# Path-weight chunks moved between stages, radial order changed, ten warming matmuls

### Which function is being tuned?

```python
# layer 0: N = 128, D = 512, H = 8 heads
xn = layer_norm(x, ln1_w, ln1_b)
q, k, v = jnp.split(xn @ w_in.T + b_in, 3, axis=-1)
attn = jax.nn.softmax(q @ k / sqrt(64) + add_mask)          # mask: edges and the diagonal
x = x + (attn @ v) @ w_out.T + b_out
x = x + jax.nn.relu(layer_norm(x, ln2_w, ln2_b) @ w1.T + b1) @ w2.T + b2   # 512 -> 2048 -> 512
# layer 1: E = 4096 edges, MUL = 128
x0, x1 = lin_irreps(node_feats, W_up0, W_up1)
h = edge_feats                                              # 4096 x 8
for W in (W_mlp1, W_mlp2, W_mlp3):
    h = SILU_2MOM * jax.nn.silu(h @ W / sqrt(W.shape[0]))   # 4096 x 64
w1, w2, w3, w4 = jnp.split(h @ W_mlp4 / 8, 4, axis=-1)      # tpw: 4096 x 512
s0, s1 = x0[sender], x1[sender]
p1, p2, p3 = w1 * s0 * y0, w2 * s0 * y1, w3 * s1 * y0
p4 = w4 * einsum('eum,em->eu', s1, y1) / SQRT3
msg = segment_sum([p1, p4, p2, p3], receiver)
```

### Which lines change?

The tables of stages shift: four chunks instead of two stand ahead of the transposes of the probabilities, four instead of six in the feed-forward stage, and chunks 30 and 31 behind the first two gathers, whose matmuls with `xup_hi` no longer wait for `xup_lo`. Chunk 30 is copied out by ScalarE, not VectorE. The second radial layer runs in one piece ahead of the transposes of the normed input, on TensorE and ScalarE. Ten warming matmuls instead of twelve open the kernel. The products of chunks 30 and 31 with `y0` stand in the message loop.

```diff
--- before.py
+++ after.py
@@ -28,18 +28,20 @@
-T_SOFT, T_PROBT, T_ATTN, T_PROJ, T_NORM2, T_MLP, T_DOWN, T_NORM3, T_LIFT = 2, 4, 6, 8, 15, 17, 23, 27, 28
-DOWN_AT = (4, 6, 8, 10, 12, 14)
+T_SOFT, T_PROBT, T_ATTN, T_PROJ, T_NORM2, T_MLP, T_DOWN, T_NORM3, T_LIFT = 4, 6, 8, 10, 17, 19, 23, 27, 28
+DOWN_AT = (5, 8, 11, 14)
+T_GATHER = 30
+Y0_LATE_AT = (9, 15)
 POOL_OH = 10
 Y0_POOL = 5
-WARM = 12
+WARM = 10
 UNROLL = 4
 PATH_SCALE = SILU_2MOM * HID ** -0.5
 LAG = 3
 FEAT_ROWS = 32 * (SB - 1) + 2 * RB
 
 
-BANK = [4 + p % 4 if p < T_MLP else 5 + (p - T_MLP) % 3 if p < T_DOWN else (5, 6, 7, 4)[(p - T_DOWN) % 4]
+BANK = [4 + p % 4 if p < T_MLP else 5 + (p - T_MLP) % 3 if p < T_DOWN else (5, 6, 7, 4, 5, 4, 5, 6, 7)[p - T_DOWN]
         for p in range(EC)]
 
 
@@ -226,7 +228,7 @@
             sem(n) for n in ("up_mm", "up_act", "up_lo", "down_step", "down_mm", "res_ready"))
         w2_rounded, w2_split = sem("w2_rounded"), sem("w2_split")
 
-        lift_mm, lift_ready = sem("lift_mm"), sem("lift_ready")
+        lift_mm, xup_hi_ready, lift_ready = sem("lift_mm"), sem("xup_hi_ready"), sem("lift_ready")
         gsel_ready, ysel_ready, split_pool = sem("gsel_ready"), sem("ysel_ready"), sem("split_pool")
         y0_in, y0_pool = sem("y0_in"), sem("y0_pool")
         t0_ready, ac_ready, ac_rounded, ac_left = sem("t0_ready"), sem("ac_ready"), sem("ac_rounded"), sem("ac_left")
@@ -243,7 +245,7 @@
         out_ready = [sem(f"out_ready_{g}") for g in range(2)]
 
 
-        by_dve = (24, 27, 30)
+        by_dve = (24, 27)
 
 
         y0_on_the_way = tuple(p for p in by_dve if p >= T_DOWN)
@@ -435,11 +437,10 @@
                                    bias=cols[:, b + j:b + j + 1]).then_inc(hT_act, 1)
 
             radial(0, range(SB))
-            radial(1, (0, 1))
+            radial(1, range(SB))
             act.wait_ge(in_cols, 16)
             act.wait_ge(hT_ready, 1)
             xn_out(C_LN1W, C_LN1B)
-            radial(1, (2, 3))
             radial(2, range(SB))
             act.preload_act_table(ACT.Exp)
 
@@ -514,10 +515,11 @@
             act.wait_ge(onehots, 2 * EC - POOL_OH)
             act.wait_ge(onehots_pool, POOL_OH)
             weigh(0, 0, True)
-            tpw_out(range(T_NORM3, EC))
+            tpw_out(range(T_NORM3, T_GATHER))
+            weigh(1, 1, True)
             first_product(0, 0)
-            weigh(1, 1, True)
             first_product(1, 1)
+            tpw_out(range(T_GATHER, EC))
             for k in range(2, UNROLL):
                 rounded(k - 2, k - 2)
                 first_product(k, k)
@@ -738,10 +740,10 @@
             link(dve.tensor_scalar(nscale[:, :], rstd[:, :], MUL ** -0.5, None, ALU.mult))
             tpw_out(range(T_NORM3, T_LIFT))
             dve.wait_ge(lift_mm, 1)
-            link(dve.tensor_scalar(xup_hi[:, :], P[2][:, :], nscale[:, :], None, ALU.mult))
+            dve.tensor_scalar(xup_hi[:, :], P[2][:, :], nscale[:, :], None, ALU.mult).then_inc(xup_hi_ready, 1)
+            dve.wait_ge(xup_hi_ready, 1)
             dve.scalar_tensor_tensor(out=xup_lo[:, :], in0=P[2][:, :], scalar=nscale[:, :], in1=xup_hi[:, :],
                                      op0=ALU.mult, op1=ALU.subtract).then_inc(lift_ready, 1)
-            tpw_out(range(T_LIFT, EC))
 
             def messages(c, k, first):
 
@@ -763,17 +765,18 @@
                 dve.tensor_tensor(p[:, 5, :], dot, w[:, 3, :], ALU.mult).then_inc(prod_ready, 1)
 
             dve.wait_ge(y0_in, UNROLL)
-            dve.wait_ge(*taken(EC - 1))
+            dve.wait_ge(*taken(T_GATHER - 1))
             for k in range(UNROLL):
                 messages(k, k, True)
-            for p in y0_late:
-                times_y0(p)
-
             dve.wait_ge(tpw_dve, len(by_dve))
-            dve.wait_ge(y0_in, EC - len(y0_by_pool) - len(y0_on_the_way))
+            dve.wait_ge(y0_in, T_DOWN)
             dve.wait_ge(y0_pool, len(y0_by_pool))
             for c in range(UNROLL, EC):
+                if c == min(y0_late):
+                    dve.wait_ge(y0_in, T_DOWN + len(y0_late))
                 messages(c, c % UNROLL, False)
+                if c in Y0_LATE_AT:
+                    times_y0(y0_late[Y0_LATE_AT.index(c)])
             dve.wait_ge(scattered, EC)
             for g in range(2):
                 dve.tensor_copy(msg[:, 2 * g:2 * g + 2, :],
@@ -893,11 +896,10 @@
             pe.wait_ge(in_feat, 16)
             radial(0, range(SB))
             pe.wait_ge(in_wm, 16)
-            radial(1, range(2))
+            radial(1, range(SB))
             pe.wait_ge(consts_ready, 4)
             pe.wait_ge(h_ready, 2)
             transposes(blocks(zn), 4, two_banks, hT_ready)
-            radial(1, range(2, SB))
             radial(2, range(SB))
 
             pe.wait_ge(in_wqk, 16)
@@ -1011,16 +1013,27 @@
             for j in range(4):
                 last = pe.matmul(P[2][:, j * 128:(j + 1) * 128], hT[:, j, :], wup[:, min(j, 1), :], start=True, stop=True)
             last.then_inc(lift_mm, 1)
-            paths(range(T_LIFT, EC))
-            pe.wait_ge(lift_ready, 1)
-
-            def gather(c, k, first):
+            paths(range(T_LIFT, T_GATHER))
+
+            def selector(c):
+                return gsel[c // (EC // 2)][:, c % (EC // 2), :]
+
+            def gather_hi(c, k, first):
                 pe.wait_ge(gsel_ready, c + 1)
                 if not first:
                     pe.wait_ge(prod_ready, c - UNROLL + 1)
-                sel = gsel[c // (EC // 2)][:, c % (EC // 2), :]
-                pe.matmul(P[k][:, :], sel, xup_hi[:, :], start=True, stop=False)
-                pe.matmul(P[k][:, :], sel, xup_lo[:, :], start=False, stop=True).then_inc(gathered, 1)
+                pe.matmul(P[k][:, :], selector(c), xup_hi[:, :], start=True, stop=False)
+
+            def gather_lo(c, k):
+                pe.matmul(P[k][:, :], selector(c), xup_lo[:, :], start=False, stop=True).then_inc(gathered, 1)
+
+            pe.wait_ge(xup_hi_ready, 1)
+            for c in range(2):
+                gather_hi(c, c, True)
+            pe.wait_ge(lift_ready, 1)
+            for c in range(2):
+                gather_lo(c, c)
+            paths(range(T_GATHER, EC))
 
             def scatter(c, k):
 
@@ -1042,12 +1055,13 @@
                           skip_group_check=True).then_inc(scattered, 1)
 
 
-            for c in range(EC + LAG):
+            for c in range(2, EC + LAG):
                 if c == LAG:
                     pe.wait_ge(tpw_dve, len(by_dve))
                     pe.wait_ge(tpw_act, EC - len(by_dve))
                 if c < EC:
-                    gather(c, c % UNROLL, c < UNROLL)
+                    gather_hi(c, c % UNROLL, c < UNROLL)
+                    gather_lo(c, c % UNROLL)
                 if c >= LAG:
                     scatter(c - LAG, (c - LAG) % UNROLL)
 
```

### Where does the old version spend its time?

The page is one execution under the profiler, slowest core; times in us unless marked ns, Lnnn a source line. Parts: engine busy times, 40 slices in busy tenths (PEclk is TensorE's granted clock), DMA queues, the critical chain, the costliest instruction groups (busy, mean ns, idle before and its releaser), DMA issues.

```text
span 171.1 us, 2944 instructions
## 1 busy us (share of the span) xinstructions
PE 161.2 (94%) x939; PEld 123.6 (72%) x939; DVE 131.5 (77%) x386; ACT 121.1 (71%) x316; POOL 96.6 (56%) x104
## 2 busy tenths in 40 slices
PE   7899999799999999999699999999999988889993
PEld 2236995566799999977477777777777765789851
DVE  1699999864289878587999999989899727796441
ACT  3377981974898887647899999999999910377100
POOL 2197076051899999138486877676776741560010
PEclk9999999999999999999999999999999999999999
DMA  5799999799614000000000002894000000000001
GB/s 148 179 404 430 423 420 412 276 420 414 272 57 188 4 0 0 4 2 0 2 0 0 0 0 54 326 437 171 0 0 6 0 0 0 4 0 0 0 0 61
DMA packets 4108, 21.85 MB, mean 128 GB/s; under 512 B 717, under 2 KB 1485, under 8 KB 2174
## 3 DMA queue, kind: packets, MB, share of 16 engines
q1 hardware_dynamic: 3822, 21.26, 31.6%
q10 hardware_dynamic: 272, 0.42, 0.7%
HBM read 21.42 MB, written 0.26 MB: 127 GB/s over the span
## 4 chain that ended last, share of the span: by engine, by line
PE 74%; DVE 13%; ACT 5%; DMA 3%; POOL 2%; issue 1%; DVEq 0%; POOLq 0%
PE bank L1031 12%; PE bank L989 8%; PE bank L1041 4%; PE bank L1038 4%; PE bank L1033 4%; PE bank L1022 4%; PE bank L1023 4%; PE bank L971 4%; PE bank L876 4%; PE bank L877 3%; PE bank L972 3%; PE bank L973 3%; PE bank L858 3%; PE bank L1090 3%; DMA xs<-in_x 3%; PE bank L955 2%
## 5 line engine op out<-in xcount | busy, mean ns | idle before, releaser
L384 POOL TENSOR_TENSOR ac_lo<-prod,ac_hi 128x512 fp32r<-128x512 f32 x32 | 41.0, 1282 | 16.1 <-ACT ac_hi L511 16.1
L505 ACT ACTIVATE ysel<-oh,cols 128x128 f32<-128x128 f32 x96 | 31.3, 393 | 0.0
L1031 PE MATMUL bank<-ysel,prod 128*128 128x384 f32 x64 | 25.9, 486 | 0.9 <-DVE prod L763 0.9
L367 POOL TENSOR_SCALAR gsel<-src_i,iota_p 128x128 fp32r<-128x128 int32 x32 | 24.5, 786 | 0.0
L325 POOL TENSOR_TENSOR rstd<-ve,neghalf 128x1 f32<-128x1 f32 x6 | 4.0, 664 | 35.3 <-DVE ve L575 35.3
L414 ACT ACTIVATE tpw<-bank 128x512 f32<-128x512 f32 x29 | 15.7, 598 | 7.5 <-PE bank L877 7.4
L511 ACT ACTIVATE ac_hi<-prod 128x512 fp32r<-128x512 f32 x32 | 19.9, 621 | 0.8 <-DVE prod L760 0.7
L1033 PEld LDWEIGHTS bank<-oh,prod 128*128 128x128 f32 x64 | 12.1, 190 | 8.5
L760 DVE TENSOR_TENSOR prod<-bank,tpw 128x384 f32<-128x384 f32 x32 | 17.5, 546 | 0.0
L989 PE MATMUL bank<-hT,w 128*128 128x128 f32 x128 | 16.7, 276 | 0.0
L989 PEld LDWEIGHTS bank<-hT,w 128*128 128x128 f32 x128 | 15.9, 191 | 0.9 <-ACT hT L433 0.4
(11 more groups left out here) (172 smaller groups left out, 396.7 us busy)
## 6 DMA issues: line engine op xcount, KB each, us to landing
w<-in_w SPq DMA_DIRECT2D x8, 1024.0 KB, 17.3
l2w<-in_l2w SPq DMA_DIRECT2D x2, 2048.0 KB, 10.3
wqk<-in_wqk SPq DMA_DIRECT2D x1, 2048.0 KB, 8.2
src_i<-in_srow SPq DMA_DIRECT2D x2, 1024.0 KB, 9.4
wv<-in_wv SPq DMA_DIRECT2D x1, 1024.0 KB, 10.4
wout<-in_wout SPq DMA_DIRECT2D x1, 1024.0 KB, 13.8
brow<-in_brow SPq DMA_DIRECT2D x1, 768.0 KB, 12.0
feat_wm<-in_feat ACTq DMA_DIRECT2D x1, 280.0 KB, 4.6
```

Of the source, the lines that this page charges most:

```text
L367: pool.tensor_scalar(gsel[g][:, i, :], src_i[g][:, i * 128:(i + 1) * 128], iota_p[:, :], None, ALU.is_equal).then_inc(gsel_ready, 1)
L384: pool.tensor_tensor(ac_lo[b][:, :], prod[b][:, 1:5, :].rearrange("p q u -> p (q u)"), ac_hi[b][:, :], ALU.subtract).then_inc(ac_left, 1)
L505: last = act.activation(ysel[k][:, m, :], one, ACT.Copy, scale=y_of(c, m + 1))
L1031: pe.matmul(P[7][:, 0:384], p[:, 0, :], ysel[k][:, :, :].rearrange("p m n -> p (m n)"), start=first, stop=last, skip_group_check=True)
```

### How long did it take before?

| | |
|---|---|
| median of 3 runs | 172.91 us |
| profiled execution, its own time | 172.84 us |
| span of its trace | 171.1 us |
| granted TensorE clock | 1.00 |
| TensorE matmul busy | 161.2 us (94%) |
| VectorE, ScalarE, GpSimd busy | 131.5, 121.1, 96.6 us |
| chain of waits by engine | PE 74%, DVE 13%, ACT 5%, DMA 3%, POOL 2% |
| VectorE busy, 16.0 to 31.5 us | 15.03 of 15.50 us |
| TensorE matmul busy, 45.05 to 73.7 us | 28.65 of 28.65 us |
| TensorE matmul busy, 84.9 to 143.0 us | 57.58 of 58.10 us |

### What did the forecast say?

VectorE was taken to bound the kernel up to the softmax, TensorE from about 44 to 80 us and in the message loop. 0.5 + 0.9 + 1.0 - 0.94 + 0.1 = 1.6 us, cut to 1.3: 174.2 us, between 172.9 and 175.1.

### What happened to the run time?

Change in run time: +2.4%.

The changed kernel takes 177.03 us (median of 4 runs, 176.85 to 177.34) against 172.91 us: ratio 1.0245, 95% interval 1.0233 to 1.0257. The span of the trace went from 171.1 to 174.7 us, the profiled execution's own time from 172.84 to 176.85 us.

The account below looks back on a forecast made before the run.

Parts of the forecast that it names:

- Later transposes of the normed input: Ahead of the softmax: two more radial matmuls stand before these transposes, so they and VectorE come some 0.5 us later.
- Collision with GpSimd: Ahead of the softmax: VectorE waits out four GpSimd operations, not three, for about 0.9 us more.
- The lowered clock: At the softmax: no clock term; two more chunks were to fill the 0.95 us TensorE waits for probabilities.
- The wait for banks: At the softmax: chunks 4 and 5 need banks of chunks 0 and 1; second transposes and projection move about 1.0 us.
- The feed-forward stage: This TensorE-bound stage loses two chunks of two matmuls at 0.23 us: 0.94 us less.
- Behind the lift: The first product follows a weighting of about 1 us instead of ScalarE's 0.60 us copy: 0.1 us later.
- The sum: Whole kernel: terms give 1.6 us more, of which 1.3 is taken: 174.2 us; chance of slower 0.75.
- The way to the other side: Radial order hides wholly, bank wait shrinks to a few tenths, the 0.94 us stay: 172.3 us; chance of faster 0.15.

### Why the kernel became slower, and where the prediction failed

**The main cause.** The kernel takes 4.1 us more because the probabilities of the softmax are ready 1.9 us later, and because TensorE, which has nothing to do meanwhile, comes back at half its clock, which costs 1.6 us. The radial order does this, since it brings GpSimd's subtractions 1.1 us earlier, onto more of VectorE's, and ends TensorE's own work earlier: the kernel before with only this order and the ten warming matmuls took 175.99 us against 172.76, ratio 1.0208. With only the chunk tables and the new gathers it took 173.32 us, ratio 1.0035. The ten warming matmuls are not the cause: with twelve the changed kernel took 177.60 us and its clock still fell.

**Later transposes of the normed input: right.** The prediction had VectorE start `hT`, the first operation behind these transposes, 0.5 us later, since two more radial matmuls stand ahead; it was 0.57 us (10.96 to 11.53). Its own parts, 1.72 less 0.38 less 0.7, make 0.64 and not 0.5. Of the parts, the two warming matmuls left out brought the first radial matmul forward by 0.58 us (5.99 to 5.41), not 0.7.

**Collision with GpSimd: the mechanism was right, the term too small.** The prediction put 0.9 us for VectorE waiting out four GpSimd operations in place of three. From `hT` to the probabilities it lost 1.35 us (1.92 less 0.57). `w4lo`, the low half of the weights (0.69 to 1.75 us), and the first two low halves of the radial result (0.69 to 1.65) were slowed, 2.97 us in all; the last low half (1.66 to 0.69) and the mask (0.85 to 0.23) were freed, 1.59 us. So VectorE did meet four, but the new meetings cost about 1 us each, and of the two that went the mask's had cost only 0.62 us. With GpSimd's subtractions held back until VectorE had done its own, `w4lo` and the four low halves took 0.69 us each, which shows the cause; that kernel took 175.10 us. The Trainium skill, page "SBUF — State Buffer", section "SBUF: two separate sides", says that VectorE, in a two-port mode or with two SBUF inputs, and GpSimd share a port pair as an exclusive lock, which whichever starts first holds for its whole instruction. The traces agree: VectorE's slow subtractions ended about 0.55 us behind the end of a GpSimd operation, one after another. With the radial order and ten warming matmuls alone, `w4lo` started 0.06 us ahead of GpSimd's first subtraction and kept its 0.69 us, while that one took 1.76 us.

**The lowered clock: missing from the prediction, and its largest error.** The prediction counted TensorE's wait for the probabilities only as time that two chunks could fill, and put nothing for what the wait does to the clock. This is the step that failed. With the start 1.92 us later and TensorE's own work done 1.15 us earlier, the wait grew from 0.95 to 3.08 us even with those chunks in it. The granted clock then stood at 0.50 from about 35.5 to 38.9 us, and the matmuls of a chunk came every 0.43 us instead of 0.23. With the wait filled by thirteen matmuls whose results nothing uses the clock stayed at 1.00 and the stretch to the feed-forward stage shrank from 16.19 to 14.61 us: 1.58 us. The Trainium skill, page "TensorE: Matmul & The Clock Gate", section "Part 1: The HAM clock gate", has the array, with one or two cores of the chip busy, run at either 1.2 or 2.4 GHz; by that rule, 0.50 and 1.00 are all that the traces should show in a steady stretch, and they agree.

**The wait for banks: right.** The prediction said that chunks 4 and 5 would wait for ScalarE's copies of chunks 0 and 1, and that the projection would move by about 1.0 us. TensorE waited 0.90 us there in four of the five kernels with four chunks ahead of the transposes (0.64 us with twelve warming matmuls, where the clock was already low in the transposes); with the tables alone the stretch grew by 1.14 us at full clock, and the projection (36.72 to 37.65) and the feed-forward stage (45.05 to 45.98) began 0.93 us later. Two chunks are 0.94 us of TensorE's time, so moving them from the feed-forward stage to the softmax returned nothing: the idle time they filled came back as a wait for a bank.

**The feed-forward stage: right.** Two chunks fewer stand there; 0.94 us less was predicted, 0.91 us measured (0.94 with the tables alone).

**Behind the lift: the path was right, its cost did not come.** Chunks 30 and 31 were computed while `xup_lo` was being made, so moving them gained next to nothing. The first product follows a weighting now and a copy before, as predicted; 0.1 us more was put for it, and the stretch became 0.07 us shorter.

**The sum.** The prediction's own terms gave 1.6 us and were cut to 1.3, for 174.2 us, with 172.9 to 175.1 as the range; 177.03 us lies outside. The direction was right. What lacked is 1.6 us of clock, 0.5 us of the late probabilities (1.92 for 1.4), the 0.3 us taken off the sum, and 0.4 us that lie outside the recorded span: an execution took 2.15 us more than its span, before 1.74. The last was 1.8 us with the radial order alone and 2.1 to 2.3 us with the tables alone, so it goes with the tables. One semaphore more in the kernel before did not bring it (172.58 us against 172.65), and no other part of the tables and gathers was tried: this stays open.

**The way to the other side.** The prediction named a case in which the radial order hides wholly, because GpSimd's subtractions also end earlier, and the wait for a bank shrinks to a few tenths. They did end earlier (27.49 for 28.75 us), but this freed only one low half and the mask, 1.59 us against 2.97 lost; the wait for the bank was 0.90 us. It would have needed VectorE to have slack ahead of the softmax; before, it was busy 15.03 of 15.50 us there. TensorE's work did end 1.1 us earlier, and this only lengthened its wait.

### What carries over to other kernels?

When a change makes a stage wait longer, look at what the waiting engine does next. Here the price for TensorE was not the later start alone, 1.9 us, but also the matmuls behind the wait at half the clock, 1.6 us. Before an engine off the critical path is made earlier, look at what the critical engine does at that moment; GpSimd 1.1 us earlier cost VectorE more than it gave anyone. Work moved into idle time needs its buffers free there as well, or the idle time returns as a wait for a bank.

### What did the runs show that was not expected?

- The clock fell after quite short waits. With GpSimd held back, TensorE waited 1.24 us, did four transposes and waited 0.90 us, and the clock fell; the mean clock was 0.99 in three of four executions. The kernel with the tables alone, with one wait of 0.90 us there, had a mean clock of 0.996 or more in five of five executions, the kernel before, with 0.95 us, in 24 of 25; the other one had 0.99 and took 175.79 us.
- The low clock did not last equally long in executions of one program: the kernel with twelve warming matmuls took 176.73 and 176.83 us at a mean clock of 0.990, and 178.37 and 178.39 us at 0.981.
- An operation on 128x4 elements took 1.30 us in place of 0.17 when it met a GpSimd subtraction, while a reduction over 128x512 elements beside one took its usual 0.69 us.
